# Two attentions of eight batches each: the batch loop of four engines written out

## The edit

The work and its order are the same; batch numbers in waits and addresses become constants. SyncE keeps its loop in the first attention (`batches(sp, batch)`). One of the eight places, the others are alike (act, pool, dve and pe, in each attention):

```diff
@@ -816,7 +819,8 @@
                             pe.wait_ge(max_read, A_MAXIMA)
                             ffn.transpose_x(pe, 0)
 
-            batches(pe, batch)
+            for b in range(B):
+                batch(b, b % 2, b == 0, b == B - 1)
             for w in range(QUADS - PV_LAG, QUADS):
                 weighted_values(B - 1, (B - 1) % 2, w)
             ffn.up(pe, 0)
```

More of the change, by code:

```diff
@@ L372, in batch @@
                             ffn.transposed(act, 0)
-            batches(act, batch)
+            for b in range(B):
+                batch(b, b % 2, b == 0, b == B - 1)
             sums_of(B - 1, 3)
@@ L450, in batch @@
                 add_output_bias(b, first)
-            batches(pool, batch)
+            for b in range(B):
+                batch(b, b % 2, b == 0, b == B - 1)
             ffn.invert_deviation(pool, 0)
@@ L620, in batch @@
                             ffn.centre(dve, 0)
-            batches(dve, batch)
+            for b in range(B):
+                batch(b, b % 2, b == 0, b == B - 1)
             ffn.scale_bias(dve)
```

## The program it belongs to

```python
x = x + _L0_xattn_ref(_layernorm(x, axis=-1), ctx_1024, ctx_1024, mask, ...)   # 16 heads of 16
x = x + _L0_ffn_ref(_layernorm(x, axis=-1), ...)
x = x + _L1_xattn_ref(_layernorm(x, axis=-1), ctx_1024, ctx_1024, ...)
x = x + _L1_ffn_ref(_layernorm(x, axis=-1), ...)

# _L0_xattn_ref
score = jnp.einsum('bhqd,bhkd->bhqk', qh, kh) / np.sqrt(HEAD_DIM)
score = jnp.where(kv_mask[:, None, None, :], score, -10000.0)
out = jnp.einsum('bhqk,bhkd->bhqd', jax.nn.softmax(score, axis=-1), vh)

# _L1_xattn_ref: heads of q and k are layer-normalised first
attn = jax.nn.sigmoid(jnp.einsum('bhqd,bhkd->bhqk', qh, kh))
x = jnp.einsum('bhqk,bhkd->bhqd', attn, vh)
```

## The kernel as it stood

| | before |
|---|---|
| time, median of 3 runs | 1695.38 us (1687.7 to 1697.1) |
| the profiled execution's own time | 1696.28 us |
| its span in the profile | 1694.5 us |
| TensorE matmul busy | 1448.3 us (85%), 6906 instructions |
| VectorE busy | 906.6 us (54%), 2098 instructions |
| ScalarE busy | 801.0 us (47%), 1455 instructions |
| GpSimd busy | 484.3 us (29%), 463 instructions |
| mean granted TensorE clock | 0.93 |
| score matmuls of the softmax attention | from 56.4 to 628.9 us |

### Profiler output for the unedited kernel

The page is one execution under the profiler, slowest core; times in us unless marked ns, Lnnn a source line. Parts: engine busy times, 40 slices in busy tenths (PEclk is TensorE's granted clock), DMA queues, the critical chain, the costliest instruction groups (busy, mean ns, idle before and its releaser), DMA issues. The chain is left out here.

```text
span 1694.5 us, 23171 instructions
## 1 busy us (share of the span) xinstructions
PE 1448.3 (85%) x6906; PEld 687.2 (41%) x6906; DVE 906.6 (54%) x2098; ACT 801.0 (47%) x1455; POOL 484.3 (29%) x463
## 2 busy tenths in 40 slices
PE   3999998999899989998599989989992069999994
PEld 1232433323233325554223333333331048877773
DVE  2878777686777754432444335434426822233194
ACT  1365555464555662322487767767770021112260
POOL 3213122120303013240321122122211035556565
PEclk8799999898999999999799999999995579999997
DMA  8636163452617021120664575467435014445552
GB/s 140 137 57 84 39 71 58 53 75 42 78 28 84 23 61 52 52 91 13 87 66 76 83 87 77 75 81 90 72 53 178 6 32 112 112 115 148 137 185 86
DMA packets 130830, 135.52 MB, mean 80 GB/s; under 512 B 20574, under 2 KB 118246, under 8 KB 130726
## 3 DMA queue, kind: packets, MB, share of 16 engines
q1 hardware_dynamic: 121798, 120.33, 39.4%
q0 software_dynamic: 7920, 13.12, 3.7%
q10 hardware_dynamic: 1008, 0.92, 0.2%
HBM read 54.61 MB, written 24.64 MB: 47 GB/s over the span
## 5 line engine op out<-in xcount | busy, mean ns | idle before, releaser
L513 DVE TENSOR_REDUCE a_neg_max<-a_max 128x1 f32<-128x512 f32 x512 | 325.1, 681 | 99.2 <-PE a_max L696 93.1
L347 ACT ACTIVATE arena<-a_score 128x512 f32<-128x512 f32 x512 | 280.6, 598 | 201.2 <-PE a_score L717 195.3
L1453 ACT ACTIVATE c_probs<-c_score 128x512 f32<-128x512 f32 x512 | 268.3, 621 | 79.0 <-PE c_score L1744 63.0
L696 PE MATMUL a_max<-a_k_stack,a_q_stack 97*128 97x512 bf16 x512 | 207.3, 407 | 32.7 <-DVE a_neg_max L513 17.4
L717 PE MATMUL a_score<-a_q_stack,a_k_stack 100*128 100x512 bf16 x512 | 201.5, 397 | 20.2 <-DMA a_q_stack<-a_neg_rows 12.7
L1744 PE MATMUL c_score<-c_q_stack,c_k_stack 96*128 96x512 bf16 x512 | 156.0, 388 | 34.2 <-DMA c_q_stack<-c_parts 22.1
L2591 PE MATMUL e_ps_y<-d_w,e_hT 128*128 128x256 f32 x640 | 141.5, 383 | 3.8 <-DVE e_y L2482 3.0
L731 PE MATMUL a_pv<-arena,a_v_ones 128*32 128x512 f32 x1024 | 143.2, 633 | 0.2 <-ACT a_sums L328 0.2
L2576 PE MATMUL e_ps_h<-e_xT,d_w 128*128 128x320 f32 x512 | 142.1, 439 | 0.5 <-ACT e_xT L2362 0.5
L2369 ACT ACTIVATE e_hT<-e_ps_h,d_b 128x640 f32<-128x640 f32 x64 | 50.7, 793 | 191.4 <-PE e_ps_h L2576 191.4
L1758 PE MATMUL c_pv<-c_probs,arena 128*32 128x512 f32 x1024 | 139.1, 615 | 0.0
(11 more groups left out here) (357 smaller groups left out, 1971.5 us busy)
## 6 DMA issues: line engine op xcount, KB each, us to landing
d_w<-mw SPq DMA_DIRECT2D x16, 1024.0 KB, 7.5
a_k_stack<-a_parts SPq DMA_DIRECT2D x96, 128.0 KB, 4.3
a_q_stack<-a_parts SPq DMA_DIRECT2D x96, 128.0 KB, 6.2
c_k_stack<-c_parts SPq DMA_DIRECT2D x96, 128.0 KB, 5.5
c_q_stack<-c_parts SPq DMA_DIRECT2D x96, 128.0 KB, 7.5
a_q_stack<-fw SPq DMA_DIRECT2D x16, 512.0 KB, 4.1
a_ctxT<-ctxT SPq DMA_DIRECT2D x8, 512.0 KB, 3.8
a_values<-a_sums SPq DMA_DIRECT2D x128, 32.0 KB, 2.0
```

The costliest lines, as they stand in the source:

```text
L347: nc.scalar.activation(probs[:, kc, hh, :], ps_score[hh % 2][:], ACT.Exp, scale=SCALE).then_inc(probs_ready, 1)
L513: nc.vector.tensor_reduce(neg_max[:, (v // HG) % 2, s, v % HG:v % HG + 1], ps_max[(4 * v + s) % MX_RING][:], AX.X, ALU.max, negate=True).t ...
L696: nc.tensor.matmul(ps_max[(4 * v + s) % MX_RING][:], q_stack[par][0:K_MAX, v, s * P:(s + 1) * P], k_stack[par][0:K_MAX, v, :], start=True, ...
L1453: nc.scalar.activation(probs[:, kc, hh, :], ps_score[hh][:], ACT.Sigmoid, scale=SCALE).then_inc(probs_ready, 1)
```

## Timing with the edit

Faster: a run takes 1.3% less time than it did.

| | before | after |
|---|---|---|
| time, median of 4 runs each | 1696.24 us (1687.70 to 1700.16) | 1677.76 us (1669.93 to 1684.04) |
| the profiled execution's own time | 1696.28 us | 1684.04 us |
| its span in the profile | 1694.5 us | 1682.3 us |
| instructions | 23171 | 20220 |
| mean granted TensorE clock | 0.93 | 0.929 |

The ratio is 0.9868, with a 95% interval of 0.9833 to 0.9903: the kernel became 16 to 28 us faster. The profiled execution of after is the slowest of its four, so the profiles show only 12.2 us of it.

The account below looks back on a forecast made before the run. In both attentions the engines were taken to wait for one another step by step, with TensorE nearly full. Softmax 13 us plus sigmoid 10 us gave 23 us, so 1695.4 - 23 = 1672 us, between 1660 and 1684.

Parts of the forecast that it names:

- the stalls at the jumps are the gain: Both attentions: removing two jumps back per stream, with the stalls they drag behind them, saves 23 us.
- The sigmoid attention's term: Sigmoid attention: steps of 61.49 us with a jump, 55.00 without, 13 us for two jumps; 10 us taken, as DMA waits may surface.
- The softmax attention's term: Softmax attention, batches 1 to 6: of 18.9 us excess, 10 to 19 us from two jumps with after-effects; 13 us taken.
- The two jumps in each of the four streams: Both attentions: the change removes two jumps back in every one of four engine streams, and the stalls behind them; 23 us together.
- the constants save nothing between jumps: Both attentions, between jumps: constants save only register work that no engine waits for; no gain expected.
- The way to the other side: Longer straight streams stall, 2.28 us per added body, or SyncE comes late; jumps give nothing: about 1714 us; slower had 0.03.

## Looking back

### Why the prediction was right: stalls at the jumps, of two engines

**The main cause.** ScalarE and VectorE stood still at the end of a loop pass until the instructions at the far target of the jump had come: the trace has code arriving within each of the four stalls, one packet in ScalarE's and two in VectorE's. ScalarE lost 7.85 and 7.19 us at the two jumps of the sigmoid attention, VectorE 2.28 and 2.23 us at those of the softmax attention, and TensorE, which lives from both, waited with them. With the loops of these two engines alone written out the kernel took 1677.20 us, and with all four 1677.76, against 1696.24 before. ScalarE alone gave 1687.38, against 1697.67 for the kernel before beside it.

**That the stalls at the jumps are the gain was right, and that it is the loading of code is borne out from four sides.** With all register arithmetic kept and only the jumps gone it took 1673.85 us. With jumps over a handful of instructions put into the written-out kernel it took 1681.33 us, and neither ScalarE nor VectorE stood at them for 2 us or more without a cause in the profile. With the loops kept and a hint in each pass, the same two engines no longer stood at their jumps. And the second queue of code, which serves these engines, had 67 packets with the loops, 35 with the same loops and the hint. How far back a target must lie to cost a stall is not shown.

**The sigmoid attention's term came near.** I took 10 us for it; between batches 1 and 6 it became 10.3 us shorter (290.60 to 280.26). Some 7 us of that are the jumps: at a like clock of 0.97 (a share of full speed, the mean over the step) the two steps with a jump took 61.49 and 60.90 us, two without 57.66 and 57.69. The rest is that two steps ran at 0.97 after and three before. With the jumps gone, the registers kept, and three such steps, the attention took 283.72 us, 6.9 less than before. The 13 us that the rows suggested compared a step at 0.97 with one at 1.00:

```profile
967.30:1028.79 61.49, 54.11 (x289) 20.71 (x286) 25.38 (x57) 42.43 (x81) 13.62 (x14) 0.97 0.56 78
1028.79:1083.79 55.00, 52.25 (x289) 20.44 (x286) 24.95 (x57) 42.53 (x81) 13.63 (x14) 1.00 0.61 86
```

These are two steps of before, the first with a jump (stretch, length, busy times of the engines, then the granted clock, DMA share and GB/s). Two of after, both without:

```profile
907.14:962.23 55.09, 52.19 (x288) 20.37 (x284) 24.97 (x57) 42.54 (x81) 13.63 (x14) 1.00 0.63 87
962.23:1019.89 57.66, 53.84 (x288) 20.84 (x284) 24.96 (x57) 42.54 (x82) 13.62 (x14) 0.97 0.59 83
```

**The softmax attention's term isn't refuted, but its working doesn't hold.** From batch 1 to batch 6 this attention took 376.31 us, 18.9 more than five times its shortest step. I took 13 of that for the jumps, a lowered TensorE clock included as their after-effect. The profiled execution of after took 370.60 us, 5.7 less. At a like clock a step with a jump was only 1.2 to 1.4 us longer. If VectorE's late work costs the next step as much again, an estimate from those two figures, the two jumps are worth some 5 us. One pair of such next steps fits that, both at 0.95: 75.42 us before, and 74.17 for a step without a stall, in the kernel with hints on three engines. The weak step is the choice of the shortest step, 71.48 us at a clock of 0.98, as the length of all: the largest excess was in the step at the lowest clock, 79.60 us at 0.89. That the lower clock is owed to the jumps isn't shown. Without any, steps ran at 0.91 to 1.00 and took 77.30 to 69.52 us, which of them are hit differs from profile to profile, and the mean clock of whole executions was 0.925 to 0.931 after and 0.924 to 0.935 before.

Yet 5.7 us is the least that any kernel without VectorE's stall shows. In the profiles of the five others the same stretch took 358.95 to 366.00 us, 10.3 to 17.4 less than before. By the times, ScalarE alone gave 10.3 us (1697.67 to 1687.38), and beside it on the same chip the kernel with registers and no jumps and the one with short empty loops took 14 and 6 us less again (1673.85 and 1681.33). So 13 us lies within what the runs show for VectorE's jumps, and that is in part luck, since much of it was read from a difference in the clock.

**The sum.** 10 + 13 = 23 us were forecast, giving 1672; the medians differ by 18.5 us (1696.24 to 1677.76). In the profiled pair the two terms are 10.3 and 5.7, and 4.1 us were lost again between the two stretches (410.72 us against 406.60, at a clock of 0.95 against 0.96). Executions of one kernel differ by up to 23 us (1686.97 to 1710.24 for the kernel before), so no single profile sizes a term.

**"The two jumps in each of the four streams" was too wide.** TensorE's and GpSimd's jumps cost nothing that shows, with 1677.20 us when these two engines kept their loops. Nor has ScalarE in the softmax attention, or VectorE in the sigmoid attention, an idle time of 0.8 us or more marked issue before the change. TensorE's code came in 37 loads with its loop and 55 without, which fits a loop whose later passes needed few loads or none; why the engines differ in this no run shows.

**That the constants save nothing between jumps was right,** as far as times can show it, by the 1673.85 us with the registers kept. **The way to the other side,** stalls in the longer straight streams or SyncE late with its transfers, did not come. No idle time of 2 us or more marked issue stands on ScalarE or VectorE in the written-out attentions, but for 4.72 us of VectorE behind the last scores of the softmax attention, which the kernel before has too. TensorE's idle time ahead of the softmax attention's scores that ended with a DMA stayed where it was, 12.9 us against 12.7; SyncE had its loop in that attention in all of these runs.

**Not tested:** why ScalarE's stall was three times VectorE's. The trace of the kernel before shows a difference: the DMA moved 118 GB/s in ScalarE's first stall, and its packet of code began only after 4.8 us; it moved 9 GB/s in VectorE's, and the packets began within 0.3 us. That the code waited behind the data of the next batch is likely, but no run took the data away.

### What to carry to other kernels

Look for idle time marked "issue" on every engine where a loop pass begins: others can wait for it (TensorE 1.10 us behind VectorE's 2.35), and here it came at both jumps (7.85 and 7.19 us, 2.28 and 2.23). Write out the loop of the engine that shows it; in this kernel the engines without such a stall could keep theirs (1677.20 us, 1677.76 with all written out), and the register work needed no cure (1673.85 us with it). Compare steps only at the same granted clock before giving the difference to a cause.

### What the runs showed of the hardware that was not expected

The hint took the stalls at the jumps away (7.85 and 7.19 us of ScalarE, 2.28 and 2.23 of VectorE) and put one where the loop ends: on TensorE 8.06 us, and 1.74 without its hint, so that on four engines it gained nothing (1696.11 us) and on three it gained most (1683.37 us). VectorE too stood longer behind its first loop with the hint, 8.32 and 7.24 us marked issue in the two kernels that have it, against 4.71 to 4.86 in the six others. These two kernels also had VectorE idle for 4.20 and 3.89 us, marked issue, in a later loop of the router that the edit doesn't touch, where neither the kernel before nor the changed one shows such a gap. Code that has moved is a likely reason, but it wasn't tested.

How long an engine stood went with how busy the DMA was. TensorE's 8.06 us are like ScalarE's 7.85 in this: one packet of code arrived within each, while the DMA moved 121 and 118 GB/s. In VectorE's 2.28 us it moved 9 GB/s.
